# Attention passes of a graph network: node values two groups ahead, exponents one group ahead, four aggregate banks in the narrow pass

## The chip, the cores and the metric

One core of a Trainium2 chip runs the whole network in one launch. The metric is the device time in microseconds (us) from the first to the last instruction of the program. The engines are TensorE (PE, its weight loads PEld), VectorE (DVE), ScalarE (ACT), GpSimd (POOL) and SyncE (SP), which here issues most transfers. Each runs its own queue of instructions in order, and they wait for each other on semaphores.

## What is computed

Four graph layers over 3125 nodes with 128 features and 100,000 edges that are sorted by destination. The change lies in layers 2 and 3, which both are attention: each edge gets a score per head (4 heads), the scores are turned into weights by an exponential, and each node sums the weighted rows of its edges' sources.

```python
# layer 2: heads of 32 features each ("narrow")
e = leaky_relu(a_s[src] + a_d[dst], 0.2)
e = exp(e - segment_max(e, dst)[dst])
denom = segment_sum(e, dst)
agg = segment_sum(xw[src] * (e / denom[dst])[:, :, None], dst)
# layer 3: each head weights the whole row of 128 ("wide")
ex = exp(e - segment_max(e, dst)[dst])
h_prime = segment_sum((ex / segment_sum(ex, dst)[dst])[:, :, None] * Wh[src], dst)
```

The kernel shifts the scores and divides by the sums after the aggregation, so that the pass over the edges only forms the exponentials and the two weighted sums.

## The kernel before

Edges are kept in 832 tiles of 128. Two tiles make a unit, four units a group (8 tiles, 1024 edges), and two groups a body of the loop, one for each half `q` of the double buffers; there are 104 groups. All edges of a unit belong to one block of 128 nodes, so that a one-hot matrix (edge by node in the block) turns the sum by destination into a matmul. One-hots are built in an earlier layer and read back from memory in bfloat16, as are, for the wide pass, the turned ones (node by edge). The rows of the edges' sources are read back too.

`stage_attend` runs once per attention layer, with `wide` false and then true. Its engines each have a hand-written order; `over_bodies` runs the first body, the loop and the last body. Per group g:

- SyncE (from L1732 on) loads the one-hots of group g+2 (`load16`, L1742), its rows (`load`, L1738) and, wide only, its turned one-hots (`load_turned`, L1745). In its loop body for g it first waits for the cast of g. Wide: it then waits for the values of g, issues `load_turned` of g+2, waits for all aggregates of g, issues `load16` of g+2, waits until g is scaled, issues `load` of g+2. Narrow: it waits for the transposes of g, issues `load16`, waits until g is scaled, issues `load`.
- TensorE: `turn` (narrow only, `turn_onehots`, L932) transposes the one-hots of a group into a PSUM bank `tp`. `values` (L1868) multiplies turned one-hots with the node values `adm` into a bank `em`. For each unit, once VectorE has scaled it (`s_rd`) and, wide, ScalarE too (`s_ra`), two tiles are aggregated into a bank `pa` (L1895 and L1896 wide, L1899 narrow). There are two such banks; a bank is free once its add is done (`s_acc`). Before, `values` of g+1 follow unit 1 of g, and `turn` of g+2 follows unit 2.
- VectorE: for each unit it scales the rows (`wr`, L1953 wide, L1957 narrow), then adds the aggregate of two units earlier into `acc` (L1932, L1933). `exponents` of g+1 (L1914 to L1922) follow unit 2 and need the values of g+1.
- ScalarE: `onehots` casts the one-hots of g+1 to float32 (L1800), `turned` (narrow) copies the transposes of g+1 out of PSUM (L1807), `weights` takes the exponential for g+1 (L1814). Wide, it also scales two of the four heads of each unit (L1837). Before, the copy follows unit 0, the cast unit 1, the weights unit 3.
- GpSimd (wide) splits the weights into three bfloat16 parts (L1784 to L1790).

The block of each unit is read from a table `bmap`, which holds a copy shifted by each lag that an add may have (`LAGS` copies, L447).

Of the kernel before, what the change touches and what calls it, by code (L numbers as in the profile page):

```python
# [23 lines left out]
BF16 = mybir.dt.bfloat16  # L24
# [4 lines left out]
P = 128  # L29
# [28 lines left out]
AR = 96  # L58
REC = AR // 2 + 4
F_NORM, F_DST, F_SRC, F_HW = (AR // 2 + j for j in range(4))  # L60
LAGS = 3
BIG = 1.0e30
EPS = 1e-5
CB = 5
# [47 lines left out]
def unique(name, used={}):  # L112

    used[name] = used.get(name, 0) + 1
    return f"{name}_{used[name]}"
# [22 lines left out]
def bank(ctx, nc, name):  # L138
    return ctx.enter_context(nc.psum_tensor(unique(name), [P, 512], F32))
# [528 lines left out]
def over_bodies(eng, body):  # L668

    body(0, True, False)  # L670
    with eng.Fori(1, BODIES - 1) as i:
        body(i, False, False)
    body(BODIES - 1, False, True)
# [1021 lines left out]
def stage_attend(p, k, score, adm, acc, kept, wide, loads=()):  # L1695
# [7 lines left out]
    s_w16, s_sp = p.sig("weight_parts"), p.sig("split_chain")  # L1703
    s_em, s_z, s_w, s_c = p.sig("pre"), p.sig("added"), p.sig("relu"), p.sig("dve_chain")
    s_rd, s_ra, s_agg, s_acc, s_lw = p.sig("scaled"), p.sig("spread"), p.sig("agg"), p.sig("acc"), p.sig("weights")
    LAG = 2
    A = PARTS * 2 * HEADS
    DH = HEADS // 2
    with ExitStack() as ctx:
# [14 lines left out]
        else:  # L1724

            wr = f32(ctx, nc, "wr", [P, 2, GT, W + HEADS])
            w = wr[:, :, :, W:W + HEADS]
        tp = [ctx.enter_context(nc.psum_tensor(unique("tp"), [P, GT * P], BF16)) for q in range(2)]
        em = [bank(ctx, nc, f"em{q}") for q in range(2)]
        pa = [bank(ctx, nc, f"pa{q}") for q in range(2)]  # L1730
        pd = [bank(ctx, nc, f"pd{q}") for q in range(2)] if wide else None
        with nc.Block() as block:  # L1732
            @block.sync
# [58 lines left out]
            @block.scalar  # L1792
            def _(act):
                def onehots(i, g, q, first):
                    if not first:
                        act.wait_ge(s_agg.sem, s_agg.at(4 * g - 4))
                        p.apart(act)
                    act.wait_ge(s_l16[q].sem, s_l16[q].at(16 * (i + 1)))
                    p.apart(act)
                    act.copy(oh[:, q].rearrange("p t n -> p (t n)"), oh16[:, q].rearrange("p t n -> p (t n)")).then_inc(s_oh.sem, 1)  # L1800

                def turned(g, q, first):
                    if not first:
                        act.wait_ge(s_em.sem, s_em.at(g - 1))
                        p.apart(act)
                    act.wait_ge(s_turn.sem, s_turn.at(g + 1))
                    act.copy(oht[:, q].rearrange("p t n -> p (t n)"), tp[q][:]).then_inc(s_oht.sem, 1)  # L1807

                def weights(g, q, first):
                    if not first:  # L1810
                        act.wait_ge(s_agg.sem, s_agg.at(4 * g - 4))
                        p.apart(act)
                    act.wait_ge(s_z.sem, s_z.at(g + 1))
                    act.activation(w[:, q], z[:, q], ACT.Exp).then_inc(s_w.sem, 1)  # L1814
                if not wide:
                    turned(0, 0, True)
                onehots(0, 0, 0, True)
                weights(0, 0, True)

                def body(i, first, last):  # L1820
                    for q in range(2):
                        g = 2 * i + q
                        for v in range(GU):
                            u = 4 * g + v
                            if wide:
                                if v == 0:
                                    act.wait_ge(s_w.sem, s_w.at(g + 1))
                                    p.apart(act)
                                act.wait_ge(s_row[GU * q + v].sem, s_row[GU * q + v].at(landed * (i + 1)))
                                p.apart(act)  # L1830
                                if not (first and q == 0):
                                    act.wait_ge(s_agg.sem, s_agg.at(u - GU + 1))
                                    p.apart(act)
                                for t in range(2):
                                    j = 2 * v + t
                                    for h in range(DH, HEADS):
                                        last_i = act.activation(wr[:, v, t, h * D:(h + 1) * D], rows[:, q, j, :], ACT.Copy,  # L1837
                                                                scale=w[:, q, j, h:h + 1])
                                last_i.then_inc(s_ra.sem, 1)
                            if v == 0 and not wide and not (last and q == 1):  # L1840
                                turned(g + 1, 1 - q, first and q == 0)
                            if v == 1 and not (last and q == 1):
                                onehots(i + q, g + 1, 1 - q, first and q == 0)
                        if not (last and q == 1):
                            weights(g + 1, 1 - q, first and q == 0)
                over_bodies(act, body)

            @block.tensor
            def _(pe):
                def turn(i, g, q, first):  # L1850
                    pe.wait_ge(s_l16[q].sem, s_l16[q].at(16 * (i + 1)))
                    if not first:
                        pe.wait_ge(s_oht.sem, s_oht.at(g - 1))
                    turn_onehots(pe, k, oh16, tp, q, s_turn)
# [16 lines left out]
                if not wide:  # L1871
                    turn(0, 0, 0, True)
                    turn(0, 1, 1, True)
                values(0, 0, 0, True)

                def body(i, first, last):
                    for q in range(2):
                        g = 2 * i + q
                        for v in range(GU):
                            u = 4 * g + v  # L1880
                            pe.wait_ge(s_rd.sem, s_rd.at(u + 1))
                            if v == 0:
                                pe.wait_ge(s_w.sem, s_w.at(g + 1))
                                pe.wait_ge(s_oh.sem, s_oh.at(g + 1))
                                if wide:
                                    pe.wait_ge(s_w16.sem, s_w16.at(g + 1))
                                    pe.wait_ge(s_l16[q].sem, s_l16[q].at(16 * (i + 1)))
                            if wide:
                                pe.wait_ge(s_ra.sem, s_ra.at(u + 1))
                            if not (first and q == 0 and v < 2):  # L1890
                                pe.wait_ge(s_acc.sem, s_acc.at(u - 1))
                            for t in range(2):
                                j = 2 * v + t
                                if wide:
                                    pe.matmul(pa[v % 2][:, 0:W], oh[:, q, j, :], wr[:, v, t, :], start=t == 0, stop=t == 1)  # L1895
                                    mm = pe.matmul(pd[v % 2][:, 0:PARTS * HEADS], oh16[:, q, j, :], w16[:, q, j].rearrange("p c h -> p (c h)"),  # L1896
                                                   start=t == 0, stop=t == 1)
                                else:
                                    mm = pe.matmul(pa[v % 2][:, 0:W + HEADS], oh[:, q, j, :], wr[:, q, j, :], start=t == 0, stop=t == 1)  # L1899
                            mm.then_inc(s_agg.sem, 1)  # L1900
                            if v == 1 and not (last and q == 1):
                                values(i + q, g + 1, 1 - q, first and q == 0)
                            if v == 2 and not wide and not last:
                                turn(i + 1, g + 2, q, False)
                over_bodies(pe, body)

            @block.vector
            def _(dve):
# [15 lines left out]
                def add(u, x, b):  # L1924
                    dve.wait_ge(s_agg.sem, s_agg.at(u + 1))
                    if not (isinstance(u, int) and u == 0):
                        dve.wait_ge(s_acc.sem, s_acc.at(u))
                    n = W if wide else W + HEADS
                    a = acc[:, bass.ds(b, 1), 0:n].rearrange("p a f -> p (a f)")
                    if wide:  # L1930
                        c = acc[:, bass.ds(b, 1), W:W + PARTS * HEADS].rearrange("p a f -> p (a f)")
                        dve.tensor_tensor(c, c, pd[x % 2][:, 0:PARTS * HEADS], ALU.add)  # L1932
                    dve.tensor_tensor(a, a, pa[x % 2][:, 0:n], ALU.add).then_inc(s_acc.sem, 1)  # L1933

                exponents(0, 0, True)

                def body(i, first, last):
                    for q in range(2):
                        g = 2 * i + q
                        blocks = unit_blocks(nc, dve, k, g, LAG)  # L1940
                        for v in range(GU):
# [18 lines left out]
                            last_i.then_inc(s_rd.sem, 1)  # L1960
                            if not (first and x < LAG):
                                add(u - LAG, (x - LAG) % BU, blocks[v])
                            if v == 2 and not (last and q == 1):
                                exponents(g + 1, 1 - q, first and q == 0)
                over_bodies(dve, body)
                blocks = unit_blocks(nc, dve, k, GROUPS, LAG)
# [207 lines left out]
```

## Time and profile before

| | us |
|---|---|
| median of 3 runs | 8850.86 (8847.2 to 8853.93) |
| profiled execution | 8824.47 |
| its span, first to last instruction | 8822.8 |
| narrow pass in it (first load to last add) | 5962 to 6500 |
| wide pass in it | 7706 to 8691 |

Over the whole span TensorE is busy 61%, VectorE 55%, ScalarE 24%, GpSimd 57%. These shares are means over stages with different limits. What the change does is read from its two passes: per group, who waits for whom last. Times in the timeline are microseconds from the start of the span; a line gives start, duration, engine, source line, operation, output and inputs, and in brackets the idle time of the engine before it with what ended it.

### The profile page before, as it was taken

To read this page: it belongs to the slowest core of one execution; us is meant where nothing else is said; L and a number is where in the kernel's file an instruction comes from. 1 tells how busy PE (TensorE), PEld (TensorE's weight loads), DVE (VectorE), ACT (ScalarE), POOL (GpSimd) and SP (SyncE) were. 2 spreads that over 40 slices of the span, in tenths; PEclk is the share of its full clock that TensorE was granted. 3 is DMA by queue.
4 is the path that set the end of the run, shared out by engine and by line. 5 is a ranking of instruction groups with operands and counts; after the bars stand their busy time and mean duration, and the time that the engine had idled before them with its cause. 6 is when DMAs were issued, how large, how long until landed. Compare 5 with 4: busy or idle time off the path is not lost. (4 is left out here: it accounts for less than half of the span.)

```text
span 8822.8 us, 126591 instructions
## 1 busy us (share of the span) xinstructions
PE 5379.9 (61%) x26770; PEld 3298.3 (37%) x26771; DVE 4836.3 (55%) x10466; ACT 2123.4 (24%) x4878; POOL 5005.6 (57%) x5373
## 2 busy tenths in 40 slices
PE   2000055555688886888874566557756555588888
PEld 1000044444566664666653111115531111133334
DVE  6333233333555555555544666666656666577775
ACT  1000044444222222222221000004420000066663
POOL 5777777777477772777750777760017777511110
PEclk9555565566899998999996666669976776699999
DMA  5111144445455663655650444454434444533331
GB/s 220 32 31 31 38 137 138 136 138 126 132 177 175 177 178 70 179 174 177 175 124 13 108 108 107 107 94 148 153 95 107 107 110 106 96 110 114 109 113 45
DMA packets 670137, 1040.09 MB, mean 118 GB/s; under 512 B 122515, under 2 KB 392120, under 8 KB 669016
## 3 DMA queue, kind: packets, MB, share of 16 engines
q1 hardware_dynamic: 481240, 607.55, 21.9%
q0 software_dynamic: 184768, 416.45, 20.0%
q10 hardware_dynamic: 4032, 15.08, 0.4%
q14 instruction: 71, 0.58, 0.0%
q8 instruction: 26, 0.43, 0.0%
HBM read 784.46 MB, written 254.15 MB: 118 GB/s over the span
## 5 line engine op out<-in xcount | busy, mean ns | idle before, releaser
L690 POOL DMA_INDIRECT rows<-t_mlp,src x1664 | 1605.0, 965 | 763.1 <-issue 407.3
L690 POOL DMA_INDIRECT rows<-t_both,src x1664 | 1653.4, 994 | 529.1 <-issue 493.7
L1627 DVE TENSOR_REDUCE tmax<-vb 128x4 f32<-128x1024 f32 x832 | 1016.2, 1221 | 776.5 <-PE vb L1595 774.6
L1594 PE MATMUL vb<-masked,away 128*128 128x512 bf16 x1664 | 918.8, 552 | 427.4 <-DVE spread L1608 412.8
L1057 DVE TENSOR_TENSOR hs<-pp,rows 128x512 f32<-128x512 f32 x832 | 574.7, 691 | 1051.7 <-DMA rows<-t_mlp,src 938.1
L690 POOL DMA_INDIRECT rows<-t_rel,hw x832 | 854.3, 1027 | 266.3 <-issue 241.7
L479 POOL DMA_INDIRECT sorted_records<-rec,idx x782 | 771.1, 986 | 305.5 <-issue 238.1
L991 ACT ACTIVATE h<-hs 128x512 f32<-128x512 f32 x832 | 524.9, 631 | 1653.7 <-DVE hs L1057 1417.7
L1022 PE MATMUL pp<-wp,at 117*128 117x256 bf16 x3328 | 659.8, 280 | 421.6 <-DVE hs L1057 358.9
L1595 PE MATMUL vb<-spread,tile 128*128 128x512 bf16 x1664 | 916.3, 551 | 0.0
L1895 PE MATMUL pa<-wr,oh 128*128 128x512 f32 x1664 | 827.8, 638 | 129.7 <-ACT wr L1837 122.8
L1002 PE MATMUL pa<-h,oh 128*128 128x257 f32 x3328 | 891.4, 392 | 0.0
L1024 PE MATMUL pp<-pdst,oht 128*128 x4992 | 845.7, 278 | 0.0
L861 PE MATMUL pa<-wr,oh 128*128 128x128 f32 x1664 | 466.2, 430 | 501.4 <-ACT wr L820 493.2
L837 PE MATMUL pr<-ident,rbuf 128*96 128x128 bf16 x832 | 110.2, 314 | 881.8 <-DMA rbuf<-sorted_records 881.8
L1002 PEld LDWEIGHTS pa<-h,oh 128*128 128x128 f32 x3328 | 588.0, 197 | 62.5 <-ACT h L991 0.7
L1570 ACT COPY score_parts<-rows 128x128 f32<-128x128 f32 x208 | 61.9, 298 | 2156.8 <-DMA rows<-t_both,src 2156.8
L861 PEld LDWEIGHTS pa<-wr,oh 128*128 128x128 f32 x1664 | 363.2, 303 | 573.4 <-ACT wr L820 320.5
L1022 PEld LDWEIGHTS pp<-wp,at 117*128 117x128 bf16 x3328 | 303.3, 99 | 655.3 <-DVE hs L1057 487.5
L1594 PEld LDWEIGHTS vb<-masked,away 128*128 128x128 bf16 x1664 | 205.9, 124 | 915.1 <-DVE tmax L1627 650.9
L1024 PEld LDWEIGHTS pp<-pdst,oht 128*128 128x128 bf16 x4992 | 494.5, 99 | 80.8
L1465 POOL IOTA row<- 128x1 int32 x2 | 0.3, 126 | 913.9 <-ACTq L1462 913.9
(272 smaller groups left out, 8084.9 us busy)
## 6 DMA issues: line engine op xcount, KB each, us to landing
edge_rows<-rows SPq DMA_DIRECT2D x208, 512.0 KB
rows<-edge_rows SPq DMA_DIRECT2D x208, 512.0 KB, 3.7
oht<-turned_onehots SPq DMA_DIRECT2D x312, 256.0 KB, 3.7
at<-attr_t SPq DMA_DIRECT2D x416, 156.0 KB
oh<-onehots SPq DMA_DIRECT2D x208, 256.0 KB, 3.0
at<-attr_t SPq DMA_DIRECT2D x416, 78.0 KB
onehots<-oh SPq DMA_DIRECT2D x104, 256.0 KB, 2.0
turned_onehots<-oht SPq DMA_DIRECT2D x104, 256.0 KB, 2.1
```

Of the source, the lines that this page charges most:

```text
L479: pool.indirect_dma_start(out=k["records"], out_offset=bass.IndirectOffsetOnAxis(ap=idx[:, q, j:j + 1], axis=0), in_=rec[:, q, j, :], in_o ...
L690: pool.indirect_dma_start(out=self.rows[:, slot // GU, 2 * (slot % GU) + t, :], out_offset=None, in_=self.table, in_offset=bass.IndirectOf ...
L861: mm = pe.matmul(o, oh[:, q, 2 * v + t, :], wr[:, q, 2 * v + t, :], start=t == 0, stop=t == 1)
L991: act.activation(h1[:, v % 2, :, 0:MH], hs[:, v % 2], ACT.Relu).then_inc(s_relu.sem, 1)
L1002: mm = pe.matmul(pa[w % 2][:, 0:MH + 1], oh[:, w // GU, 2 * (w % GU) + t, :], h1[:, w % 2, t, :], start=t == 0, stop=t == 1)
L1022: pe.matmul(o, at[:, q, c, j * P:(j + 1) * P], wp[:, c, :], start=c == 0, stop=False)
L1024: mm = pe.matmul(o, oht[:, q, j, :], pdst[:, bass.ds(blocks[v], 1), c, :].rearrange("p a f -> p (a f)"), start=False, stop=c == PARTS - 1)
L1057: dve.tensor_tensor(hs[:, v % 2].rearrange("p t f -> p (t f)"), pp[v % 2][:], ga.rows[:, q, 2 * v:2 * v + 2, :].rearrange("p t f -> p (t f)"),
L1594: pe.matmul(o, away[:, q, j, :], a["masked"][:].rearrange("p h e -> p (h e)"), start=True, stop=False)
L1595: mm = pe.matmul(o, a["tile"][:, j, :], spread[:, q].rearrange("p h e -> p (h e)"), start=False, stop=True)
L1627: dve.tensor_reduce(tmax[:, v, :], vb[:, 2 * (v % 2):2 * (v % 2) + 2, :].rearrange("p t (h e) -> p h t e", h=HEADS), AX.XY, ALU.max).then_ ...
L1895: pe.matmul(pa[v % 2][:, 0:W], oh[:, q, j, :], wr[:, v, t, :], start=t == 0, stop=t == 1)
```

## The change

In both passes `values` is computed for group g+2 during group g, where it was g+1. `exponents` of g+1 move on VectorE from behind unit 2 to behind unit 1. `weights` of g+1 move on ScalarE from behind unit 3 to ahead of it. In the wide pass `values` keep their place behind unit 1, and the two `tp` banks, which it doesn't use, are no longer reserved. In the narrow pass `pa` has four banks instead of two and the add trails by three units instead of two (`LAG`, so `LAGS` grows to 4); `turn` of g+2 moves on TensorE from behind unit 2 to behind unit 0, `values` from behind unit 1 to behind unit 3; on ScalarE the cast of g+1 moves to unit 0, and `turned` copies group g+2, behind unit 1. SyncE's code is the same.

```diff
--- before.py
+++ after.py
@@ -58,7 +58,7 @@
 AR = 96
 REC = AR // 2 + 4
 F_NORM, F_DST, F_SRC, F_HW = (AR // 2 + j for j in range(4))
-LAGS = 3
+LAGS = 4
 BIG = 1.0e30
 EPS = 1e-5
 CB = 5
@@ -1703,7 +1703,7 @@
     s_w16, s_sp = p.sig("weight_parts"), p.sig("split_chain")
     s_em, s_z, s_w, s_c = p.sig("pre"), p.sig("added"), p.sig("relu"), p.sig("dve_chain")
     s_rd, s_ra, s_agg, s_acc, s_lw = p.sig("scaled"), p.sig("spread"), p.sig("agg"), p.sig("acc"), p.sig("weights")
-    LAG = 2
+    LAG, NPA = (2, 2) if wide else (3, 4)
     A = PARTS * 2 * HEADS
     DH = HEADS // 2
     with ExitStack() as ctx:
@@ -1725,9 +1725,9 @@
 
             wr = f32(ctx, nc, "wr", [P, 2, GT, W + HEADS])
             w = wr[:, :, :, W:W + HEADS]
-        tp = [ctx.enter_context(nc.psum_tensor(unique("tp"), [P, GT * P], BF16)) for q in range(2)]
+        tp = None if wide else [ctx.enter_context(nc.psum_tensor(unique("tp"), [P, GT * P], BF16)) for q in range(2)]
         em = [bank(ctx, nc, f"em{q}") for q in range(2)]
-        pa = [bank(ctx, nc, f"pa{q}") for q in range(2)]
+        pa = [bank(ctx, nc, f"pa{q}") for q in range(NPA)]
         pd = [bank(ctx, nc, f"pd{q}") for q in range(2)] if wide else None
         with nc.Block() as block:
             @block.sync
@@ -1814,6 +1814,7 @@
                     act.activation(w[:, q], z[:, q], ACT.Exp).then_inc(s_w.sem, 1)
                 if not wide:
                     turned(0, 0, True)
+                    turned(1, 1, True)
                 onehots(0, 0, 0, True)
                 weights(0, 0, True)
 
@@ -1822,6 +1823,8 @@
                         g = 2 * i + q
                         for v in range(GU):
                             u = 4 * g + v
+                            if v == GU - 1 and not (last and q == 1):
+                                weights(g + 1, 1 - q, first and q == 0)
                             if wide:
                                 if v == 0:
                                     act.wait_ge(s_w.sem, s_w.at(g + 1))
@@ -1837,12 +1840,10 @@
                                         last_i = act.activation(wr[:, v, t, h * D:(h + 1) * D], rows[:, q, j, :], ACT.Copy,
                                                                 scale=w[:, q, j, h:h + 1])
                                 last_i.then_inc(s_ra.sem, 1)
-                            if v == 0 and not wide and not (last and q == 1):
-                                turned(g + 1, 1 - q, first and q == 0)
-                            if v == 1 and not (last and q == 1):
+                            if v == (1 if wide else 0) and not (last and q == 1):
                                 onehots(i + q, g + 1, 1 - q, first and q == 0)
-                        if not (last and q == 1):
-                            weights(g + 1, 1 - q, first and q == 0)
+                            if v == 1 and not wide and not last:
+                                turned(g + 2, q, False)
                 over_bodies(act, body)
 
             @block.tensor
@@ -1872,6 +1873,7 @@
                     turn(0, 0, 0, True)
                     turn(0, 1, 1, True)
                 values(0, 0, 0, True)
+                values(0, 1, 1, True)
 
                 def body(i, first, last):
                     for q in range(2):
@@ -1887,21 +1889,21 @@
                                     pe.wait_ge(s_l16[q].sem, s_l16[q].at(16 * (i + 1)))
                             if wide:
                                 pe.wait_ge(s_ra.sem, s_ra.at(u + 1))
-                            if not (first and q == 0 and v < 2):
-                                pe.wait_ge(s_acc.sem, s_acc.at(u - 1))
+                            if not (first and GU * q + v < NPA):
+                                pe.wait_ge(s_acc.sem, s_acc.at(u - NPA + 1))
                             for t in range(2):
                                 j = 2 * v + t
                                 if wide:
-                                    pe.matmul(pa[v % 2][:, 0:W], oh[:, q, j, :], wr[:, v, t, :], start=t == 0, stop=t == 1)
+                                    pe.matmul(pa[v % NPA][:, 0:W], oh[:, q, j, :], wr[:, v, t, :], start=t == 0, stop=t == 1)
                                     mm = pe.matmul(pd[v % 2][:, 0:PARTS * HEADS], oh16[:, q, j, :], w16[:, q, j].rearrange("p c h -> p (c h)"),
                                                    start=t == 0, stop=t == 1)
                                 else:
-                                    mm = pe.matmul(pa[v % 2][:, 0:W + HEADS], oh[:, q, j, :], wr[:, q, j, :], start=t == 0, stop=t == 1)
+                                    mm = pe.matmul(pa[v % NPA][:, 0:W + HEADS], oh[:, q, j, :], wr[:, q, j, :], start=t == 0, stop=t == 1)
                             mm.then_inc(s_agg.sem, 1)
-                            if v == 1 and not (last and q == 1):
-                                values(i + q, g + 1, 1 - q, first and q == 0)
-                            if v == 2 and not wide and not last:
+                            if v == 0 and not wide and not last:
                                 turn(i + 1, g + 2, q, False)
+                            if v == (1 if wide else GU - 1) and not last:
+                                values(i + 1, g + 2, q, False)
                 over_bodies(pe, body)
 
             @block.vector
@@ -1930,7 +1932,7 @@
                     if wide:
                         c = acc[:, bass.ds(b, 1), W:W + PARTS * HEADS].rearrange("p a f -> p (a f)")
                         dve.tensor_tensor(c, c, pd[x % 2][:, 0:PARTS * HEADS], ALU.add)
-                    dve.tensor_tensor(a, a, pa[x % 2][:, 0:n], ALU.add).then_inc(s_acc.sem, 1)
+                    dve.tensor_tensor(a, a, pa[x % NPA][:, 0:n], ALU.add).then_inc(s_acc.sem, 1)
 
                 exponents(0, 0, True)
 
@@ -1960,7 +1962,7 @@
                             last_i.then_inc(s_rd.sem, 1)
                             if not (first and x < LAG):
                                 add(u - LAG, (x - LAG) % BU, blocks[v])
-                            if v == 2 and not (last and q == 1):
+                            if v == 1 and not (last and q == 1):
                                 exponents(g + 1, 1 - q, first and q == 0)
                 over_bodies(dve, body)
                 blocks = unit_blocks(nc, dve, k, GROUPS, LAG)
```

## Rows read from the trace of the kernel before

**Rows 1.** Busy time by stretch: PE, PEld, DVE, ACT, POOL, granted clock, DMA share, GB/s
```profile
4800.00:5960.00 1160.00, 666.46 (x1794) 213.61 (x1794) 736.59 (x1081) 48.19 (x224) 829.32 (x833) 0.68 0.42 102
7800.00:8250.00 450.00, 391.67 (x1543) 167.20 (x1542) 329.10 (x965) 287.21 (x869) 55.17 (x192) 1.00 0.35 112
```

**Rows 2.** Timeline of the wide pass, one group and the start of the next
```profile
8202.81 0.17 PE L1896 MATMUL pd<-w,oh 128*128 128x12 bf16 x1
...
8203.14 0.33 SPq L1742 DMA_DIRECT2D oh<-onehots  x1
...
8205.11 0.33 SPq L1745 DMA_DIRECT2D oht<-turned_onehots  x1
...
8205.83 1.04 ACT L1800 CAST oh<-oh 128x1024 f32<-128x1024 bf16 x1 [2.84 <-DMA oh<-onehots]
...
8206.72 0.35 PE L1868 MATMUL em<-adm,oht 128*128 x8
...
8208.18 1.12 PE L1895 MATMUL pa<-wr,oh 128*128 128x512 f32 x2 [1.11 <-ACT wr L1837]
...
8212.05 0.17 PE L1896 MATMUL pd<-w,oh 128*128 128x12 bf16 x1
...
8214.07 0.33 SPq L1745 DMA_DIRECT2D oht<-turned_onehots  x1
...
8217.61 1.12 PE L1895 MATMUL pa<-wr,oh 128*128 128x512 f32 x2 [1.30 <-ACT wr L1837]
```

**Rows 3.** One-hots, then turned one-hots, 7800 to 8690: first and last issue, landing
```profile
L1742 SPq DMA_DIRECT2D oh<-onehots x94: 332/333/333, 7801.6 to 8673.0; - x94
...
DMA to landing us min/median/max: 2.5/2.6/3.2
...
DMA to landing us min/median/max: 3.0/3.7/4.5
```

**Rows 4.** Timeline of the first groups of the wide pass
```profile
7713.75 2.05 PE L1895 MATMUL pa<-wr,oh 128*128 128x512 f32 x2 [3.31 <-DVE wr L1953]
...
7719.38 0.35 PE L1868 MATMUL em<-adm,oht 128*128 x8
...
7719.58 1.10 PE L1895 MATMUL pa<-wr,oh 128*128 128x512 f32 x2
```

**Rows 5.** Waits in the narrow pass, 6000 to 6490: us, times, longest
```profile
PE pa L1899 <- DVE acc L1933: 76.4, 146, 0.9
```

**Rows 6.** Timeline of the narrow pass, parts of two groups
```profile
6199.76 0.48 DVE L1957 TENSOR_TENSOR wr<-rows,wr 128x128 f32<-128x128 f32 x2
...
6201.28 0.33 SPq L1742 DMA_DIRECT2D oh<-onehots  x1
...
6203.44 0.36 DVE L1914 TENSOR_REDUCE ad<-em 128x64 f32<-128x192 f32 x1 [0.64 <-PE em L1868]
...
6204.52 0.48 DVE L1957 TENSOR_TENSOR wr<-rows,wr 128x128 f32<-128x128 f32 x2
...
6204.64 0.23 ACT L1814 ACTIVATE wr<-z 128x32 f32<-128x32 f32 x1 [2.09 <-DVE z L1922]
6204.64 0.62 PE L932 MATMUL tp<-ident,oh 128*128 128x128 bf16 x8 [0.53 <-DMA oh<-onehots]
...
6205.30 1.01 ACT L1807 COPY oht<-tp 128x1024 bf16<-128x1024 bf16 x1 [0.43 <-PE tp L932]
...
6206.01 0.49 DVE L1957 TENSOR_TENSOR wr<-rows,wr 128x128 f32<-128x128 f32 x2 [0.81 <-PE pa L1899]
...
6206.31 0.33 SPq L1742 DMA_DIRECT2D oh<-onehots  x1
...
6206.63 0.48 DVE L1957 TENSOR_TENSOR wr<-rows,wr 128x128 f32<-128x128 f32 x2
```

**Rows 7.** One-hots in the narrow pass, 6000 to 6490: first and last issue, landing
```profile
L1742 SPq DMA_DIRECT2D oh<-onehots x96: 332/333/333, 6001.5 to 6488.0; - x96
...
DMA to landing us min/median/max: 3.1/3.4/3.6
```

## The prediction

> **What bounds the two passes now.** I first read the profile by stretches: the change touches two stretches only, the narrow pass (5962 to 6500 us) and the wide pass (7706 to 8691 us), some 1520 of 8823 us, so everything below is per group of 1024 edges, 104 groups in each pass. In the wide pass TensorE is busy 391.67 of 450 us at a granted clock of 1.00, no other engine is near that [rows 1]. So I looked for what it waits for, in the timeline of one group [rows 2]. Call T the end of the last matmul of group g-1: 8202.81 + 0.17 = 8202.98. SyncE then issues three loads one behind the other: one-hots of g+1 at 8203.14, rows of g+1, turned one-hots of g+2 at 8205.11. ScalarE's cast of the one-hots starts at 8205.83, when the first has landed, and only behind it in its queue stand the scaled values of unit 2. TensorE has meanwhile done units 0 and 1 and the node values (8206.72), and idles 1.11 us until unit 2 at 8208.18, T + 5.20. In the next group T is 8212.05 + 0.17 = 8212.22, the turned load is issued at 8214.07, unit 2 starts at 8217.61, T + 5.39. The mean is T + 5.30. A group takes (8673.0 - 7801.6) / 93 = 9.37 us [rows 3].
>
> The narrow pass has no such single bound: VectorE and TensorE wait for each other around the exponents. The list of waits puts 76.4 us, in 146 places, on TensorE waiting for an add to free an aggregate bank [rows 5]. A group takes (6488.0 - 6001.5) / 95 = 5.12 us [rows 7].
>
> **Wide pass: values two groups ahead.** The eight value matmuls stay behind unit 1, but now they are those of group g+2 and read the turned one-hots of g+2. These are the third load behind T. Before, they were those of g+1, whose turned load had been issued a group earlier, so nobody waited. SyncE's order is untouched: the turned load of g+2 stands behind the two loads that wait for the end of group g-1. TensorE runs its queue in order, so units 2 and 3 of group g stand behind the wait.
>
> Issue is at T + 2.13 in one group and T + 1.85 in the next [rows 2]. Landing takes 3.0 to 4.5 us, 3.7 in the middle [rows 3], which gives T + 5.83 and T + 5.55. A waiter reacts 0.09 us late: the one-hot load issued at 8203.14 lands 2.6 us later by the median, 8205.74, and the cast starts at 8205.83 [rows 2, 3]. Unit 2 follows the start of the values by 0.20 us where nothing else holds it (7719.38 to 7719.58) [rows 4]. So unit 2 starts at T + 6.12 and T + 5.84, mean 5.98, instead of 5.30: **+0.68 us a group**. Units 2 and 3 then take what they took, and T of the next group moves by the same amount. The loads of groups 2 to 103 are waited for, 102 of them: **+70 us**. The ends: with every landing at 3.0 us unit 2 is late by 0.22 us in one group and still held by ScalarE in the next, +11 us; with every landing at 4.5 us it is 1.48 us, +151 us. I take the median since 102 loads average out, and keep +50 to +95.
>
> The rest of the wide edit is worth nothing. Exponents move from behind unit 2 to behind unit 1 on VectorE, weights move ahead of ScalarE's last unit: both make weights earlier, but the weights of g+1 are needed only at unit 0 of g+1, and no wait of TensorE there shows. What is queued behind the exponents on VectorE is the scaling of unit 2, due at T + 5.2 before and at T + 6 now; the exponents need about 1.1 us from T + 1, so it is still early. If that cover went, unit 2 would be later still. The two turn banks that the wide pass no longer reserves cost no time either way.
>
> **Narrow pass: the chain of the one-hot load.** Here transposes of g+2 move from behind unit 2 to behind unit 0 on TensorE, the copy of the turned one-hots stands before the weights of g+1 on ScalarE, values go to the end of the group. Call D the end of scaling of unit 3 of group g-1 on VectorE. SyncE waits for D to issue the rows of g+1, then the one-hots of g+2. With D = 6199.76 + 0.48 = 6200.24 that issue is at 6201.28, D + 1.04; with D = 6204.52 + 0.48 = 6205.00 it is at 6206.31, D + 1.31 (the loop's turn) [rows 6]. Landing takes 3.4 us (3.1 to 3.6) [rows 7], so D + 4.44 and D + 4.71. The transposes start there already before (6204.64, with 0.53 us of waiting for this load [rows 6]), so moving them ahead in the queue moves them nowhere. It only puts units 1 to 3 of group g behind the wait.
>
> From there: transposes 0.62, 0.04 to the copy (6204.64 + 0.62 to 6205.30), copy 1.01, weights 0.23, 0.09 to react: scaling of unit 0 of g+1 can start at D + 6.43 or 6.70. Then on VectorE three units at 0.62 (6206.01 to 6206.63), exponents 1.08 (6203.44 to 6204.52) and the last scaling, 0.48: 3.42 us [rows 6]. That is the D of two groups later: D + 9.85 or 10.12. The two chains run in turn on the same engine, so the slower sets the pace: 10.12 / 2 = 5.06 us a group against 5.12. I take -0.05 us x 104: **-5 us**. The ends: if landing is 3.1 for all, 4.91 us a group or -22 us; and some 0.15 us a group for gaps between VectorE instructions that my sum leaves out, +10 us.
>
> The four banks and a lag of three adds do what they say: adds no longer stand just ahead of the aggregate. But the chain above holds no aggregate, so the freed wait goes into the wait for the load.
>
> **Small things.** One more copy of turned one-hots stands ahead of the first weights, once: +1 us (1.01 for the copy [rows 6]); one more small copy of the block map at the start and one more add at the end of the pass lie between 0 and that. Sum: 70 - 5 + 1 = **+66 us**. The profiled execution took 8824.5 us (span 8822.8 and 1.7 around it); it would take 8890. The median of the runs is 26.4 us above it, and I add the same to it: 8850.9 + 66 = **8917 us**.
>
> **Rivals.**
> 1. *TensorE's clock falls in the wide pass.* Its idle time ahead of the values grows: they start 0.09 us behind the landing, at T + 5.92 or 5.64 instead of T + 3.74 (8206.72), with nothing to do in between, some 2 us in each group. For: in the edge-maximum stage, where TensorE is busy 666 of 1160 us, the granted clock is 0.68, that is about two thirds of the time at 1.2 GHz [rows 1]. Against: the wide pass stays about 80% busy (391.67 / 450 x 9.37 / 10.05) and holds 1.00 now with gaps of 1.11 us. Price: a tile at 1.2 GHz shows 2.05 us against 1.12 [rows 2, 4], and the four tiles of units 2 and 3 are on the path: at a fifth of the time 4 x 0.93 x 0.2 = 0.74 us a group, +76 us, so 8993; at two thirds, +250 us. The Trainium skill, "TensorE: Matmul & The Clock Gate", section "Loop structure matters more than you think", names just this, a wait for a DMA between groups of matmuls, as what makes the engine go cold; by that rule this rival would be the forecast.
> 2. *The banks pay in the narrow pass.* If the wait for banks is what holds it, all of it goes: 76.4 x 104 / 95 = -84 us, against +70 in the wide pass: -13, 8838 us. Against: the load chain of two groups is as long as the present pace. The Trainium skill, "Perfetto Trace Analysis", section "Optimization Strategy", reads a gap that repeats as a sign of too few buffers; by it this rival is the likelier in the narrow pass, and the row of 76.4 us does look so.
> 3. *The other side: the loads come in sooner.* Both passes hang on the time to landing of 256 KB loads. If it fell below what TensorE leaves for it, T + 3.74 less T + 2.13 or 1.61 us in the wide pass, no value would wait, and the narrow pass would take its -84: 8768 us. Nothing in the change touches the loads' order or size, and the shortest landing is 3.0 us; between 1.61 and 3.0 only a part comes.
>
> **How the numbers follow.** Forecast 66% (8875 to 8960 by the ends above), rival 1 17%, rival 2 9%, rival 3 3%, and 5% for a narrow pass that gets slower by more than its ends. A difference of 0.2%, 18 us, is about what a measurement of this kernel can tell from no change. Slower: 66 + 17 + 5 = 88%; same: most of rival 2, 8%; faster: rival 3 and a little of rival 2, 4%. The range that leaves out two in ten holds the forecast's own and half of rival 1, and stops short of rival 2: 8865 to 9000.
>
> **What would show it.** Right: in the wide pass TensorE's value matmuls follow an idle time of about 2 us put down to the turned load, the group takes about 10.05 us, and the wait of unit 2 for ScalarE is gone. In the narrow pass the waits for banks are gone, transposes wait about 1.5 us for the one-hot load, the group stays near 5.1 us. Wrong: a granted clock clearly under 1.00 in either pass (rival 1); a narrow group near 4.3 us (rival 2); values that start before T + 5 in the wide pass (rival 3).

## The result and the profile after

The changed kernel takes 9037.6 us (median of 4 runs, 9003.6 to 9048.4), the kernel before 8849.0 beside it: a ratio of 1.0208, 95% interval 1.0179 to 1.0236, some 185 us slower. The forecast was slower by 66 us, 8917, with a range from 8865 to 9000. The sign was right, the size was not. The profiled execution has a span of 9037.6 us.

First the pace of each pass, read as before from the first and the last issue of the one-hot load: narrow (6000 to 6490), then wide (7830 to 8880), and the time to landing of the turned load there.

```profile
L1742 SPq DMA_DIRECT2D oh<-onehots x95: 332/333/333, 6003.3 to 6488.3; - x95
...
L1742 SPq DMA_DIRECT2D oh<-onehots x93: 332/333/333, 7838.8 to 8873.2; - x93
...
DMA to landing us min/median/max: 3.0/3.7/4.7
```

A narrow group takes (6488.3 - 6003.3) / 94 = 5.16 us, where it was 5.12 [rows 7]. A wide group takes (8873.2 - 7838.8) / 92 = 11.24 us, where it was 9.37 [rows 3]: 1.87 us more, and x 104 that is 194 us. So the loss lies in the wide pass. The turned loads land as they did.

Busy time by stretch of the kernel after (columns as in rows 1), narrow pass, wide pass, and three tiles of the wide pass that stand in the timeline below:

```profile
6000.00:6490.00 490.00, 335.92 (x3040) 298.50 (x3040) 318.78 (x1518) 206.98 (x286) 0.00 (x0) 0.91 0.49 153
7830.00:8880.00 1050.00, 857.01 (x2984) 361.09 (x2984) 630.69 (x1862) 545.87 (x1683) 101.99 (x376) 0.93 0.29 93
8350.47:8356.24 5.77, 5.77 (x9) 2.11 (x10) 1.48 (x4) 2.20 (x8) 0.03 (x1) 0.50 0.00 0
```

The granted clock, 1.00 in the wide pass before [rows 1], is 0.93, and TensorE is busy 857.01 of 1050 us, 82%. Now the wait in the wide pass (us in total, times, longest) and the timeline of a stretch in which both things show. Value matmuls are on L1869 here, the aggregates on L1897 and L1898.

```profile
PE em L1869 <- DMA oht<-turned_onehots: 184.8, 94, 2.8
```
```profile
8349.76 0.64 PE L1869 MATMUL em<-adm,oht 128*128 x8 [2.02 <-DMA oht<-turned_onehots]
...
8350.47 2.07 PE L1897 MATMUL pa<-wr,oh 128*128 128x512 f32 x2
...
8357.32 0.17 PE L1898 MATMUL pd<-w,oh 128*128 128x12 bf16 x1
...
8359.34 0.33 SPq L1745 DMA_DIRECT2D oht<-turned_onehots  x1
...
8361.20 0.17 PE L1898 MATMUL pd<-w,oh 128*128 128x12 bf16 x1
...
8362.79 0.58 PE L1869 MATMUL em<-adm,oht 128*128 x8 [1.42 <-DMA oht<-turned_onehots]
...
8363.49 1.12 PE L1897 MATMUL pa<-wr,oh 128*128 128x512 f32 x2
...
8367.36 0.17 PE L1898 MATMUL pd<-w,oh 128*128 128x12 bf16 x1
```

In each group TensorE stands idle before its value matmuls until the turned load is in, 184.8 / 94 = 1.97 us in the mean. With T at 8357.32 + 0.17 = 8357.49 the values start at T + 5.30 and unit 2 at T + 6.00; the next T is 8367.36 + 0.17 = 8367.53, so this group takes 10.04 us, all at 2.4 GHz (granted clock 1.00). It is one of the shorter groups, with a wait of 1.42 us. The tiles of units 2 and 3 ahead of it, from 8350.47 on, follow a wait of 2.02 us, and three of them take 5.77 / 3 = 1.92 us each instead of (8361.20 - 8357.32) / 4 = 0.97: the granted clock is 0.50 there, which is 1.2 GHz (last line of the stretches above). The clock is under 1.00 in 29 of the 92 groups from 7830 to 8880.

The two parts of the 1.87 us can be read from these rows. Before its wait TensorE is done at 8361.20 + 0.17 = T + 3.88; with the mean wait of 1.97 the values start at T + 5.85, and unit 2 8363.49 - 8362.79 = 0.70 later, at T + 6.55, where it was T + 5.30. At 2.4 GHz the next T would come 10.04 - 6.00 = 4.04 us behind that, a group of 10.59 us. So some 10.59 - 9.37 = 1.22 us come from the wait, and the 0.65 us up to 11.24 from the lower clock.

### The profile page after: what moved, and what is told of

The parts are those of the page before. It is cut to its first block and busy times, and to the rows that moved or that the text cites. A ratio compares the mean times of both kernels' runs of the same rounds, so it can differ in the third digit from the quotient of the medians.

```text
span 9037.6 us, 126490 instructions
## 1 busy us (share of the span) xinstructions
PE 5442.3 (60%) x26770; PEld 3341.5 (37%) x26771; DVE 4814.2 (53%) x10467; ACT 2105.5 (23%) x4878; POOL 5000.5 (55%) x5373
## 5 line engine op out<-in xcount | busy, mean ns | idle before, releaser
L1897 PE MATMUL pa<-wr,oh 128*128 128x512 f32 x1664 | 895.2, 681 | 11.5 <-issue 1.3
L1784 POOL CAST w<-w 128x32 bf16<-128x32 f32 x104 | 21.8, 210 | 1070.7 <-ACT w L1814 1070.7
```

Source lines behind the costliest of these rows:

```text
L1897: pe.matmul(pa[v % NPA][:, 0:W], oh[:, q, j, :], wr[:, v, t, :], start=t == 0, stop=t == 1)
```

## The experiments

The times of the kernel before differ by chip, 8836 us beside the first four runs, 8854 and 8848 beside the others; ratios are to the one beside.

**Each pass by itself.** The first run puts the wide pass back and keeps the narrow one as changed, the second does the reverse.

(Both edits are shown in part: e1 also puts the wide pass's exponents back behind unit 2 and its weights behind unit 3; e4 also puts transposes, copy, cast, weights, values and exponents of the narrow pass back in their places.)

```diff
# e1, wide pass as before
-                            if v == (1 if wide else GU - 1) and not last:
+                            if wide and v == 1 and not (last and q == 1):
+                                values(i + q, g + 1, 1 - q, first and q == 0)
+                            if not wide and v == GU - 1 and not last:
                                 values(i + 1, g + 2, q, False)
...
# e4, narrow pass as before
-    LAG, NPA = (2, 2) if wide else (3, 4)
+    LAG, NPA = 2, 2
...
```

> The narrow pass as changed, the wide pass as before (values, exponents and weights back in their places). Theory: all that the change costs lies in the wide pass, where the value matmuls wait for the turned load and TensorE's clock falls behind that wait; the narrow pass is held by the chain of the one-hot load, about as long as its old pace. So 8840 to 8855 us, a wide group of 9.4 us at a granted clock of 1.00, a narrow group near 5.1 us. Rival, that the narrow pass carries part of the loss (four banks, longer lag, its clock of 0.91): over 8880 us.

> The wide pass as changed, the narrow pass as before (two banks, lag of two, old places of transposes, copy, cast, values, exponents, weights). Theory: the whole loss is here: 9025 to 9050 us, a wide group of 11.2 us. Rival, that the narrow pass adds to the loss: under 9000 us; that it gave back something: over 9060 us.

Measured: 8831.7 us with the wide pass put back, ratio 0.9999 (0.9989 to 1.0008); 9039.3 us with the narrow pass put back, ratio 1.0227 (1.021 to 1.0245). So the wide pass holds the whole loss, and the narrow pass neither gives nor takes anything that these intervals can tell. With the narrow pass as changed its clock is 0.88 (first line), and the pace is (6467.0 - 6001.6) / 91 = 5.11 us all the same.

```profile
6010.00:6480.00 470.00, 331.03 (x2935) 296.45 (x2934) 307.75 (x1467) 200.95 (x276) 0.00 (x0) 0.88 0.48 154
...
L1742 SPq DMA_DIRECT2D oh<-onehots x92: 332/333/333, 6001.6 to 6467.0; - x92
```

**The turned load out of the way.** All of the change stays, only SyncE's order differs (the edit is shortened to its sense: loop ends and the first load are not shown).

```diff
+                    if early and not end:
+                        sp.wait_ge(s_em.sem, s_em.at(g + 2))
+                        load_turned(g + 3, 1 - q)
                     sp.wait_ge(s_oh.sem, s_oh.at(g + 1))
-                    sp.wait_ge(s_em.sem, s_em.at(g + 1))
-                    load_turned(g + 2, q)
                     sp.wait_ge(s_agg.sem, s_agg.at(4 * (g + 1)))
                     load16(g + 2, q)
```

> The changed kernel whole, but in the wide pass SyncE issues the turned load of group g+3 ahead of its wait for the end of group g, not the one of g+2 behind the two loads of the next round. Values, exponents and weights stay as changed. Theory: the values no longer wait, unit 2 is again held by ScalarE's scaling behind the cast at about 5.3 us after the end of the last group, so a wide group of 9.4 us, clock 1.00, 8840 to 8855 us. Rival, that the moved exponents or weights or the values' new place cost by themselves: stays over 8950 us. Second rival, that they pay once the load is out of the way: under 8830 us.

Measured: 8829.4 us, ratio 0.9994 (0.9985 to 1.0004). By the time alone that is just under the 8830 of the second rival, but the kernel before took 8836 us beside it, so it is a tie and no gain. The wide clock and the wide pace are back, (8639.5 - 7837.3) / 86 = 9.33 us a group:

```profile
7900.00:8300.00 400.00, 348.11 (x1373) 148.66 (x1372) 290.66 (x860) 250.31 (x771) 46.31 (x170) 1.00 0.35 113
...
L1742 SPq DMA_DIRECT2D oh<-onehots x87: 332/333/333, 7837.3 to 8639.5; - x87
```

The late turned load is the cause of the whole loss, clock included. The moved values, exponents and weights cost nothing and bring nothing here.

**The wait filled.** To part the wait from the clock, TensorE gets work that nobody needs, in the wait (the line that reserves the bank `fill` is not shown).

```diff
+                            if wide and v == 1 and not last:
+                                for j in range(8):
+                                    pe.matmul(fill[:, 0:512], oh16[:, q, j, :], oh16[:, q, 0:4, :]..., start=True, stop=True)
                             if v == (1 if wide else GU - 1) and not last:
```

> The changed kernel with eight more bfloat16 matmuls of 512 columns in each wide group, between unit 1 and the values, into a bank that nobody reads: about 1.7 us of work inside a wait of about 2 us. Theory: of the 1.9 us that a wide group lost, 0.8 are the wait itself and 1.1 are matmuls at the lower clock after it. With TensorE busy through the wait the granted clock is 1.00, a wide group takes 10.0 to 10.3 us, and the whole 8920 to 8945 us, faster with more work. Rival, that the 1.1 us come from something else in the wait (later landing, bank or weights): 9030 us or more.

Measured: 8953.5 us, ratio 1.0136 (1.0119 to 1.0153). With more work that is some 64 us less than the changed kernel by the two ratios, and 86 us less than the run with the narrow pass put back, which has the same wide pass and stood beside the same kernel before. The granted clock is 1.00, a group takes (8635.8 - 7833.2) / 76 = 10.56 us:

```profile
7900.00:8300.00 400.00, 383.37 (x1507) 163.65 (x1505) 253.47 (x748) 221.40 (x684) 41.69 (x152) 1.00 0.30 98
...
L1743 SPq DMA_DIRECT2D oh<-onehots x77: 332/333/333, 7833.2 to 8635.8; - x77
```

So of the 1.87 us a group some 11.24 - 10.56 = 0.68 is the clock and 10.56 - 9.37 = 1.19 the wait for the load, close to the 0.65 and 1.22 read above. The values start as late as without the filler, at T + 5.86 in the mean against T + 5.84, so the filler, 1.89 us of work a group, costs next to nothing itself. The group of 10.0 to 10.3 us that was expected didn't come, since it rested on 1.1 us for the clock and 0.8 for the wait.

**What holds the narrow pass.** The waits of the kernel after there (6000 to 6490):

```profile
ACT oht L1807 <- PE tp L932: 210.0, 94, 3.9
...
DVE wr L1959 <- ACT wr L1814: 120.3, 65, 2.9
PE tp L932 <- DMA oh<-onehots: 115.6, 80, 2.4
...
PE pa L1901 <- DVE acc L1935: 15.1, 35, 0.6
```

TensorE's wait for aggregate banks has fallen from 76.4 us [rows 5] to 15.1, and what is late now is the predicted chain from its end back: scaling waits for weights, these stand behind the copy, that waits for the transposes, and they for the load. Three runs take the load out of it: with all of the change, with the change but two banks and a lag of two, and in the kernel before. In the first two the turned load of the wide pass is early as well (the edit is shortened as above).

```diff
+                        sp.wait_ge(s_oh.sem, s_oh.at(g + 2))
+                        sp.wait_ge(s_turn.sem, s_turn.at(g + 2))
+                        load16(g + 3, 1 - q)
-                    sp.wait_ge(s_oh.sem, s_oh.at(g + 1))
-                    sp.wait_ge(s_turn.sem, s_turn.at(g + 1))
-                    load16(g + 2, q)
                     sp.wait_ge(s_rd.sem, s_rd.at(4 * (g + 1)))
                     load(g + 2, q)
```

> The kernel with the turned load early, and in the narrow pass SyncE issues the one-hots of group g+3 ahead of its wait for the scaling of group g, not those of g+2 behind the rows of g+1. Theory: in the changed narrow pass the chain scaling, load, transposes, copy, weights, scaling of two groups later is what replaced the wait for banks. With the load out of it VectorE sets the pace at 4.2 to 4.5 us a group, 65 to 95 us less than with the turned load early alone: 8735 to 8770 us. Rival, that the narrow pass is held by VectorE and TensorE waiting for each other, load or not: within 15 us of 8830.

> The kernel with both loads early, with two aggregate banks and a lag of two units in the narrow pass instead of four and three. Tells what the banks give once no load is waited for. If they matter: 20 to 60 us over the one with four banks. If the moved exponents and values do it all: within 10 us of it.

> The kernel before with nothing changed but SyncE's order in the narrow pass: one-hots of g+3 ahead of the wait for the scaling of g. Theory: there the serial turn of values, exponents, scaling and aggregate sets the pace and the load costs only the waits of the transposes, some 0.2 us a group: 8805 to 8830 us. Rival, that the load chain already held the narrow pass before: 50 us less or more.

Measured: 8729.2 us (0.9862, interval 0.9845 to 0.9878), 8734.4 us (0.9868, 0.9852 to 0.9885) and 8843.9 us (0.9994, 0.9985 to 1.0004). The issues of the one-hot load from 6000 to 6400, in the order of the runs:

```profile
L1742 SPq DMA_DIRECT2D oh<-onehots x95: 332/333/339, 6000.5 to 6381.8; - x95
```
```profile
L1742 SPq DMA_DIRECT2D oh<-onehots x94: 332/333/339, 6002.8 to 6384.5; - x94
```
```profile
L1742 SPq DMA_DIRECT2D oh<-onehots x78: 332/333/333, 6001.4 to 6395.3; - x78
```

That is 4.06, 4.10 and 5.12 us a group. The early load alone brings nothing in the kernel before, where 20 to 45 us were expected; the new order alone brings nothing either (first experiment); both together take a fifth off a group. The banks play hardly a part: two of them, with the new order and the early load, cost 0.04 us a group. The gain of the first run over the one with the turned load early, 1.3% or some 117 us by the ratios, is larger than the 65 to 95 us expected. VectorE was to set the pace at 4.2 us or more; it is busy 328.86 of 400 us, 3.34 us a group, and TensorE 349.12, 3.54. They still wait for each other (43.9 and 36.7 us in these 400), and which of the two sets the pace was not settled.

The wait for banks shows what it was (6000 to 6400 in each run). In the kernel before it is 63.0 us; with the load early it grows to 105.2 at the same pace; with the new order as well, and still two banks, it is 21.5. So it is the tail of the serial turn of values, exponents and scaling, which takes up what the load gives free. Four banks with the early load in the old order were not run.

**What holds the wide pass otherwise.** Before the change, and with the turned load early, unit 2's scaling stands on ScalarE behind a cast that waits for its load [rows 2]. The cast moves behind unit 3's scaling, once with the turned load early, once without.

```diff
-                            if v == (1 if wide else 0) and not (last and q == 1):
+                            if v == (GU - 1 if wide else 0) and not (last and q == 1):
                                 onehots(i + q, g + 1, 1 - q, first and q == 0)
```

> The kernel with the turned load early, and in the wide pass the cast of the next group's one-hots on ScalarE behind unit 3's scaling instead of behind unit 1's. Theory: what holds a wide group, before the change and with the turned load early alike, is unit 2's scaling queued behind a cast that waits for its load, 1.1 us of TensorE in each group. With the cast last TensorE runs through: eight tiles of 0.97 and the values, 8.2 to 8.5 us a group, so 8715 to 8750 us. Rival, that the cast then comes late for unit 0 of the next group, or VectorE holds it: 8800 us or more.

> The changed kernel with the cast last in the wide pass, but with the turned load in its late place. Theory: the values' wait for the turned load comes after the point at which ScalarE's scaling of unit 2 was late, so moving the cast gives nothing here: 9020 to 9055 us. Rival, that the cast holds the changed wide pass too: under 8980 us.

Measured: 8702.4 us with the early load (0.9828, 0.981 to 0.9846), 9034.3 us without (1.0204, 1.0187 to 1.0221). With the load early, TensorE is busy the whole stretch, and a group takes (8493.1 - 7832.3) / 83 = 7.96 us, below the 8.2 expected and just eight tiles of 0.97 and 0.20 for the values:

```profile
7900.00:8400.00 500.00, 500.00 (x2004) 213.22 (x2004) 418.50 (x1257) 380.04 (x1131) 77.22 (x249) 1.00 0.41 131
...
L1742 SPq DMA_DIRECT2D oh<-onehots x84: 332/333/333, 7832.3 to 8493.1; - x84
```

Without the early load the cast's place is worth nothing: the values' wait for the turned load ends later, at T + 5.84 in the mean there too, than the T + 5.30 at which the cast let unit 2 go.

**All together.**

> Everything that helped, together: both loads early, the cast last in the wide pass, four banks. The narrow pass gave some 120 us and the wide one some 145 us, in different stretches, so they should add up: 8570 to 8600 us where the kernel before takes 8850. Less would mean that they share something.

Measured: 8593.7 us, ratio 0.9709 (0.9692 to 0.9725): 2.9% faster than the kernel before. The two gains add up, as they lie in different passes.

## Why the prediction was right and wrong

**The place and the cause were right.** The wide pass loses since the values of g+2 wait for a load that SyncE issues behind T. The issue came where it was, at T + 1.85 in the group shown (8359.34), and the landing takes 3.7 us as before. The values start at T + 5.85 in the mean, where 5.92 and 5.64 were forecast. TensorE waits 1.97 us, where some 2 were predicted, and its wait for ScalarE is not among the waits any more. The run with the turned load early shows that nothing else in the wide edit costs.

**First wrong step: 0.20 us from the values to unit 2.** It was read from rows 4, where the values follow unit 1 without a wait. Behind a wait it is 8363.49 - 8362.79 = 0.70 us, and 0.70 or 0.71 in all 92 groups; in the run with the cast last, where no value waits, it is 0.20 in every group. That is 0.50 us a group that the sum lacked: 0.68 + 0.50 = 1.18 us, where the rows give 1.22 and the run with the filled wait 1.19. Why the same eight matmuls take 0.50 longer there isn't settled. The trace shows where a part of it lies: their eight loads of weights take 0.27 us in the place that the 0.20 was read from (from 7719.35) and 0.48 behind the wait (from 8362.79), and the next tile's weights follow 0.21 us after these. No run tests the cause. This term, 102 x 0.50, is 51 us.

**Second wrong step: the clock had 17% and belonged in the sum.** The sum put nothing for it, and the range took in only half of it. The rival was described as it came, near in size: priced were 0.74 us a group at a fifth of the time at 1.2 GHz, a fifth being a guess; the profile shows 0.93, some 14% of the time, and 0.65 to 0.68 us. What spoke against it, that the pass stays 80% busy, did not decide: the pass is 82% busy, and the clock falls behind the wait in 29 of 92 groups. The Trainium skill ("TensorE: Matmul & The Clock Gate", "Loop structure matters more than you think") warns of a long wait for a DMA between every matmul, after which the engine goes cold, that is, to its lower clock. The wait here is some 2 us, once in a group of some thirty matmuls, so it isn't that section's own case, but the clock fell as it says, and the run with the filled wait agrees: the values start as late, TensorE has work until then, and the clock is 1.00. With both corrections the sum is 70 + 51 + 69 (0.68 x 102) - 4 = 186 us, against 185 measured; both were taken from the runs, so this shows that nothing large is left over, and is no test of its own.

**The narrow pass was right.** 5.06 us a group was forecast, 5.16 and 5.11 came; the transposes wait 115.6 / 80 = 1.45 us for the load, where about 1.5 was forecast. The wait for banks fell to a fifth and the pace stayed, and the chain of the load was the reason, as the runs with the load early show. Rival 2, that the banks pay, is refuted in a way that goes further than the argument did: even with the chain gone they are worth 0.04 us a group in the new order. The Trainium skill ("Perfetto Trace Analysis", "Optimization Strategy") says that a gap which repeats can mean too little room for the next tile. Here it did not need more room: with two banks the new order and the early load took most of the gap away.

**Rival 3** didn't come: landing stayed at 3.7 us. Its price for the narrow pass, 84 us with no load in the way, is near the 110 us that came once the load was issued earlier rather than faster (4.06 us a group against 5.12), but by luck: it was taken from the wait for banks, and in the kernel before the early load alone brought nothing.

## What to carry to other kernels

Whoever computes something a round earlier must also load it a round earlier: find the queue that issues the load and what stands ahead of it there, because an order that was early enough becomes a wait on the path. When two engines wait for each other, the order of the work and the place of the load may each show nothing alone and pay only together. A new regular wait on TensorE can cost more than its length: ask for the slower clock behind it, and for the later start of the matmuls after it.

## What the runs showed of the hardware that was not expected

The clock fell to 0.93 in a pass where TensorE is 82% busy, with one wait of about 2 us in each group of 10 to 14 us; before, with waits of 1.11 and 1.30 us [rows 2], it stayed at 1.00. Eight matmuls a group that nobody reads, put into the wait, brought it back to 1.00 and made the kernel some 64 to 86 us faster. Eight value matmuls hold up the next tile by 0.20 us when nothing waits, and by 0.70 us behind a wait. In the narrow pass the clock fell too, to 0.91 and 0.88, with hardly a loss: 5.16 and 5.11 us a group against 5.12, as the pace there hung on the load.
